# Graph layer on one core: the tensor product in packs of 18 columns in place of chunks of 54

### What does this kernel compute?

```python
edge_index = jnp.stack([src, dst])
h = jnp.maximum(_layernorm(x, axis=-1), 0.0)
x = x + _L0_gnn_ref(h, L0_gnn_Wq, L0_gnn_Wk, L0_gnn_Wv, L0_gnn_Wo, edge_index)   # attention over edges
h = jnp.maximum(_layernorm(x, axis=-1), 0.0)
x = x + _L1_gnn_ref(h, edge_weight, edge_attr_3, edge_index, L1_gnn_w1, L1_gnn_b1, L1_gnn_w2, L1_gnn_b2)

# _L1_gnn_ref: the tensor product, which the change rebuilds
R = jax.nn.relu(abs_distances[:, None] @ w1 + b1) @ w2 + b2      # (400000, 384) radial weights
Y = spherical_harmonics(rel_vec)
Fj = features[src]                                               # (400000, 32) gathered
for i, (mo, lo) in enumerate(RS):                                # RS = [(8, 0), (8, 1)]
    for j, (mi, li) in enumerate(RS):
        for k, lf in enumerate(range(abs(lo - li), lo + li + 1)):
            acc = acc + _NORM[i] * jnp.einsum('euv,ef,evi,ofi->euo', Rb[..., k], Yf, Fb, C)
out = out.at[dst].add(msg)                                       # sum over the edges of a node; dst is sorted
```

### Which lines change?

The tensor product goes by packs of 18 columns. The features lie in a ring of three buffers of one pack. The operands, sums, seeds, scans and the output copy are a pack's; so each pack has its own scan and its own store (174, not 58). The frame is no longer copied to PSUM: VectorE's rotations read it in SBUF. The sum of three is two tensor_tensors in place of one reduce. The flags of the scans stay in PSUM. In the prologue, 21 of the 32 fills of the scratch with zeros are issued by SyncE, 11 by ScalarE. The functions `evict` and `seeds` of ScalarE hold the same activations as before, for a pack.

```diff
--- before.py
+++ after.py
+TURN = 2 * PACKS
+SCANS = 4
...
+FILLS = 11
...
+                rows = a["qexp"][0:EDGES_PAD, :].rearrange("(p s) c -> p (s c)", s=SLOTS)
+                for j in range(FILLS, D):
+                    sp.dma_start(rows[:, j * SLOTS:(j + 1) * SLOTS], zeros[:, :]).then_inc(q_filled, 16)
...
-                for j in range(D):
+                for j in range(FILLS):
                     act.dma_start(rows[:, j * SLOTS:(j + 1) * SLOTS], zeros[:, :]).then_inc(q_filled, 16)
...
-        feat = [sb(f"feat{b}", [P, T, D]) for b in range(2)]
+        feat = [sb(f"feat{h}", [P, PACK, D]) for h in range(PACKS)]
         frame = [sb(f"frame{b}", [P, T, 9]) for b in range(2)]
 
-        ops = [sb(f"ops{b}", [P, T, 3 * JC]) for b in range(2)]
-        parts = sb("parts", [P, T, 3, 3 * VU])
+        ops = [sb(f"ops{b}", [P, PACK, 3 * JC]) for b in range(2)]
+        parts, back = sb("parts", [P, PACK, 3, 3 * VU]), sb("back", [P, PACK, 3, 3 * VU])
         prod = [sb(f"prod{r}", [P, SIX, JC, COLS]) for r in range(2)]
-        red = [sb(f"red{b}", [P, T, COLS]) for b in range(2)]
-        seed, run = sb("seed", [P, D, T1]), k["run"]
-        out = sb("out4", [P, T, D])
-
-        raw, new = (out[:, :, :].rearrange("p t c -> p (t c)")[:, n * 768:(n + 1) * 768].rearrange("p (x c) -> p x c", x=2) for n in range(2))
+        red = [sb(f"red{b}", [P, PACK, COLS]) for b in range(2)]
+        seed, run = sb("seed", [P, D, P1]), k["run"]
+        out = sb("out4", [P, PACK, D])
...
-        same_c = psF[:, 0:VU * T1].rearrange("p (c t) -> p c t", t=T1)
-        axes = psF[:, 0:9 * T].rearrange("p (t n i) -> p t n i", n=3, i=3)
+        same_c = psF[:, 0:VU * P1].rearrange("p (c t) -> p c t", t=P1)
...
+                        for h in range(PACKS):
+                            pool.wait_ge(feat_free, i * TURN + b * PACKS + h + 1)
+                            pool.sem_inc(chunk_begun, 1)
+                            for t in range(PACK):
+                                nc.gpsimd.indirect_dma_start(
+                                    feat[h][:, t, :], None, a["h2"],
+                                    bass.IndirectOffsetOnAxis(ap=src_i[b][:, h * PACK + t:h * PACK + t + 1].bitcast(U32), axis=0)).then_inc(feat_here[h], 16)
...
-                def show_axes(b, copies, last_use):
-
-                    act.wait_ge(axes_read, copies)
-                    nc.scalar.activation(psF[:, 0:9 * T], frame[b][:, :, :].rearrange("p t c -> p (t c)"), ACT.Copy).then_inc(axes_ready, 1)
-                    if last_use:
-                        act.wait_ge(axes_ready, copies + 1)
-                        act.sem_inc(frame_free, 1)
...
+                def store(i, j):
+
+                    act.wait_ge(scanned, i * (TURN * SCANS) + j * SCANS + SCANS + 1)
+                    act.wait_ge(stored, i * (TURN * 16) + j * 16 + 16)
+                    nc.scalar.activation(out[:, :, :], run[:, :, 1:P1].rearrange("p c t -> p t c"), ACT.Copy).then_inc(run_copied, 1)
+                    act.wait_ge(run_copied, i * TURN + j + 2)
+                    act.dma_start(a["state2"][0:EDGES_PAD, :].rearrange("(p s) c -> p (s c)", s=SLOTS)[:, bass.ds(i * (TURN * PACK * D) + j * (PACK * D), PACK * D)],
                                   out[:, :, :].rearrange("p t c -> p (t c)")).then_inc(stored, 16)
...
+                    for j in range(TURN):
+                        begun, more = not (first and j == 0), not (last and j == TURN - 1)
+                        if begun:
+                            evict(i, j - 1, SPP - 1)
+                            seeds(i, j - 1)
+                        evict(i, j, 0)
+                        if more:
+                            scalars(i, j + 1)
+                        if begun:
+                            store(i, j - 1)
+                        evict(i, j, 1)
+                        if j % PACKS == PACKS - 1 and not last:
+                            b = j // PACKS
+                            act.dma_start(src_i[b][:, :], sources[:, bass.ds(i * (2 * T) + (b + 2) * T, T)]).then_inc(src_loaded[b], 16)
+                        if more:
+                            turned(i, j + 1)
...
+                def rotate(step, i, j):
+
+                    f = feat[j % PACKS]
+                    vec.wait_ge(feat_here[j % PACKS], i * (2 * 16 * PACK) + (j // PACKS + 1) * (16 * PACK))
...
+                    for n in range(3):
                         step(v.tensor_tensor(parts[:, :, n, :].rearrange("p t (i u) -> p t i u", i=3),
+                                             f[:, :, VU:D].rearrange("p t (i u) -> p t i u", i=3),
+                                             frame_of(j, n).rearrange("p t (i o) -> p t i o", o=1).to_broadcast([P, PACK, 3, VU]), ALU.mult), hold=False)
...
+                def operands(step, i, j):
                     step.settle()
+                    vec.wait_ge(ops_copied, i * TURN + j + 1)
+                    vec.sem_inc(feat_free, 1)
+                    add_up = lambda n: v.tensor_reduce(ops[j % 2][:, :, n * JC + VU:(n + 1) * JC], parts[:, :, n, :].rearrange("p t (i u) -> p t u i", i=3),
+                                                       axis=AX.X, op=ALU.add)
+                    step(add_up(0), hold=False)
+                    step(add_up(1), hold=False)
+                    add_up(2).then_inc(turned_ready, 1)
+                def frame_of(j, n):
+                    at = j % PACKS * PACK
+                    return frame[j // PACKS % 2][:, at:at + PACK, n * 3:(n + 1) * 3]
...
+                def rotate_back(step, i, j):
+                    vec.wait_ge(sum_free, i * (TURN * SPP) + j * SPP + SPP + 2)
+                    for n in range(3):
+                        step(v.tensor_tensor(back[:, :, n, :].rearrange("p t (o u) -> p t o u", o=3),
+                                             red[j % 2][:, :, (n + 1) * VU:(n + 2) * VU].rearrange("p t (o u) -> p t o u", o=1).to_broadcast([P, PACK, 3, VU]),
+                                             frame_of(j, n).rearrange("p t (i o) -> p t i o", o=1).to_broadcast([P, PACK, 3, VU]), ALU.mult), hold=False)
+                def add_back(step, i, j):
+                    vec.sem_inc(red_free, 1)
+                    if j % PACKS == PACKS - 1:
+                        vec.sem_inc(frame_free, 1)
+                    vec.wait_ge(scanned, i * (TURN * SCANS) + j * SCANS + 1)
+                    step(v.tensor_copy(seed[:, :, 0], run[:, :, PACK]), hold=False)
+                    turn = lambda n: back[:, :, n, :].rearrange("p t x -> p x t")
+                    step(v.tensor_tensor(seed[:, VU:D, 1:P1], turn(0), turn(1), ALU.add))
+                    step(v.tensor_tensor(seed[:, VU:D, 1:P1], seed[:, VU:D, 1:P1], turn(2), ALU.add), hold=False)
+                def scan(step, i, j):
+                    flat = lambda x, lo: x[:, lo:lo + VU, :].rearrange("p c t -> p (c t)")
+                    step.settle()
+                    vec.wait_ge(seeded, i * TURN + j + 1)
+                    vec.wait_ge(flags_ready, i * TURN + j + 1)
+                    vec.wait_ge(run_copied, i * TURN + j + 1)
+                    for kind in range(SCANS):
+                        v.tensor_tensor_scan(flat(run, kind * VU), flat(same_c, 0), flat(seed, kind * VU), 0.0, ALU.mult, ALU.add).then_inc(scanned, 1)
...
-                before = {1: (0, 1), 2: (2,), 3: (3, 4), 4: (5, 6)}
-                ahead = {5: (0,), 6: (1, 2), 7: (3,), 8: (4,)}
+                        begun, more = not (first and j == 0), not (last and j == TURN - 1)
+                        products(i, j, 0)
+                        fold(i, j, 0)
+                        products(i, j, 1)
+                        if begun:
+                            rotate_back(step, i, j - 1)
+                        fold(i, j, 1)
+                        if begun:
+                            add_back(step, i, j - 1)
+                        products(i, j, 2)
+                        if more:
+                            rotate(step, i, j + 1)
+                        fold(i, j, 2)
+                        if begun:
+                            scan(step, i, j - 1)
+                        if more:
+                            operands(step, i, j + 1)
...
```

More of the change, by code:

```diff
@@ L885, in tensor_product @@
         sem = lambda name: ctx.enter_context(nc.semaphore(name))
-        T1 = T + 1
+        P1 = PACK + 1
         GC = SIX * COLS
@@ L893, in tensor_product @@
         src_i = [sb(f"src4_{b}", [P, T], I32) for b in range(2)]
-        feat = [sb(f"feat{b}", [P, T, D]) for b in range(2)]
+        feat = [sb(f"feat{h}", [P, PACK, D]) for h in range(PACKS)]
         frame = [sb(f"frame{b}", [P, T, 9]) for b in range(2)]
-        ops = [sb(f"ops{b}", [P, T, 3 * JC]) for b in range(2)]
-        parts = sb("parts", [P, T, 3, 3 * VU])
+        ops = [sb(f"ops{b}", [P, PACK, 3 * JC]) for b in range(2)]
+        parts, back = sb("parts", [P, PACK, 3, 3 * VU]), sb("back", [P, PACK, 3, 3 * VU])
```

(174 more changed lines are left out.)

### What does the profiler show before the change?

How to read it: one execution, slowest core, us unless ns; L and a number is a source line. 1 busy time by engine, 2 the same in 40 slices (tenths; PEclk the granted TensorE clock), 3 DMA queues, 4 the chain that set the end, 5 groups by cost and what they waited for, 6 DMA issues and landing times. The chain is left out here.

```text
span 8624.3 us, 73055 instructions
## 1 busy us (share of the span) xinstructions
PE 3568.3 (41%) x20408; PEld 2939.3 (34%) x20408; DVE 5224.2 (61%) x6900; ACT 1889.0 (22%) x1882; POOL 6383.8 (74%) x6677
## 2 busy tenths in 40 slices
PE   1000000000000000000028888888888888888882
PEld 0000000000000000000026777777777777777772
DVE  3234443344443444433338888888888888888883
ACT  0123333233332233322201111111111111111110
POOL 6777777777777777777667777777777777777764
PEclk8555555555555555555559999999999999999996
DMA  7334334343444344443212222222222222222220
GB/s 301 86 109 113 113 111 123 110 113 109 115 118 115 110 112 114 115 120 109 73 40 58 70 66 74 67 71 67 70 67 69 71 66 71 66 70 66 70 69 28
DMA packets 400156, 794.18 MB, mean 92 GB/s; under 512 B 164766, under 2 KB 242318, under 8 KB 388094
## 3 DMA queue, kind: packets, MB, share of 16 engines
q1 hardware_dynamic: 157528, 459.39, 18.5%
q0 software_dynamic: 213216, 166.16, 9.4%
q10 hardware_dynamic: 29382, 168.33, 4.9%
HBM read 499.75 MB, written 293.61 MB: 92 GB/s over the span
## 5 line engine op out<-in xcount | busy, mean ns | idle before, releaser
L979 POOL DMA_INDIRECT feat<-scratch_h,src x3132 | 3015.2, 963 | 974.9 <-issue 954.5
L529 POOL DMA_INDIRECT kv<-scratch_kv,src_i x3132 | 2966.7, 947 | 959.5 <-issue 959.5
L1220 DVE TENSOR_TENSOR prod<-psR,ops 128x384 f32<-128x384 f32 (+1 forms) x3132 | 1914.8, 676 | 12.1 <-PE psR L995 12.0
L1005 PE MATMUL psS<-prod,ident 128*128 128x192 f32 x11136 | 1896.2, 326 | 0.5 <-ACT red L1098 0.5
L1005 PEld LDWEIGHTS psS<-prod,ident 128*128 128x128 f32 x11136 | 1826.5, 190 | 35.8 <-issue 1.7
L790 PE MATMUL psA<-ident,tail 128*36 128x128 f32 x3 | 0.8, 413 | 3934.6 <-DVEq L815 3934.6
L790 PEld LDWEIGHTS psA<-ident,tail 128*36 128x36 f32 x3 | 0.3, 127 | 3934.8 <-DVEq L815 3934.7
L994 PE MATMUL psR<-whigh,stack 128*128 128x384 f16 x3132 | 1073.3, 343 | 276.6 <-DVE prod L1220 267.5
L995 PE MATMUL psR<-wlow,capped 128*128 128x384 f16 x3132 | 1063.3, 340 | 0.0
L680 DVE TENSOR_TENSOR qk<-psQ,kv 128x1728 f32<-128x1728 f32 x58 | 113.5, 1958 | 1558.2 <-DMA kv<-scratch_kv,src_i 1558.2
L1098 ACT ACTIVATE red<-psS,scales 128x192 f32<-128x192 f32 x522 | 219.9, 421 | 3136.7 <-PE psS L1008 3134.1
(11 more groups left out here) (253 smaller groups left out, 3847.1 us busy)
## 6 DMA issues: line engine op xcount, KB each, us to landing
w_row<-in_wT SPq DMA_DIRECT2D x232, 432.0 KB, 7.0
stack<-scratch_hid SPq DMA_DIRECT2D x174, 576.0 KB
scratch_state<-out ACTq DMA_DIRECT2D x58, 1080.0 KB
scratch_qexp<-zeros ACTq DMA_DIRECT2D x32, 1566.0 KB, 44.0
kv<-scratch_kv,src_i POOLq DMA_INDIRECT x3132
qin<-scratch_qexp SPq DMA_DIRECT2D x58, 864.0 KB, 4.4
scratch_hid<-high SPq DMA_DIRECT2D x232, 216.0 KB, 3.2
scratch_hid<-low SPq DMA_DIRECT2D x232, 216.0 KB, 3.6
```

The lines of the kernel that those rows point to most:

```text
L529: nc.gpsimd.indirect_dma_start(kv[b][:, t, :], None, a["kv"], bass.IndirectOffsetOnAxis(ap=src_i[b][:, t:t + 1].bitcast(U32), axis=0)).the ...
L979: nc.gpsimd.indirect_dma_start(feat[b][:, t, :], None, a["h2"], bass.IndirectOffsetOnAxis(ap=src_i[b][:, t:t + 1].bitcast(U32), axis=0)).t ...
L1005: nc.tensor.matmul(psS[:, 0:GC].rearrange("p (t c) -> p t c", c=COLS), ident[:, :], prod[r][:, :, j, :], start=(n == 0), stop=False)
L1220: v.tensor_tensor(to[:, :, :, lo:lo + n], psR[:, g % 2, :, frm:frm + n * JC].rearrange("p t (j u) -> p t j u", j=JC), ops[b][:, ts, x * JC ...
```

### What were the times without the change?

| what | value |
|---|---|
| time before, median of three | 8627.49 us (8623.79 to 8627.9) |
| profiled execution: its own time, its span | 8626.05 us, 8624.3 us |
| tensor product: first gather, first VectorE work on it, first products | at 4412.51, 4482.40, 4491.95 us |
| one chunk in VectorE (6014.36 to 6082.85) | 68.5 us, of which idle 6.27 for the gathered features, 2.66 for the frame in PSUM |
| a product step with its fold | 4.2 to 4.4 us |
| rotation, 128x1296 (L1191, L1237) | 1.50 us each, three per chunk and direction |
| sum of three, reduce of 128x3888 (L1248) | 4.52 us |
| scan, 128x440 (L1257) | 1.05 us each, four per chunk |
| copy of the scanned chunk, 128x1728, ScalarE (L1072) | 3.42 us |
| wait for ScalarE's Sqrt (L164), which stands behind the 32 fills | 66.8 us |
| busy: PE, DVE, ACT, POOL | 41%, 61%, 22%, 74% |

### What happened to the run time?

Change in run time: +3.6%.

The kernel with the change takes 8935.79 us (median of 8 runs, 8934.95 to 8940.6) against 8627.16 us before on the same chip: 308.6 us slower, ratio 1.036 (95% interval 1.0348 to 1.0371). The profiled execution took 8928.33 us with a span of 8926.5 us. The direction was forecast. The time was not: 8660 us was predicted with a range up to 8900.

A forecast was written before the change was run, and what follows sets the result against it. The prediction took GpSimd's gathers to set the pace, 22.8 us per 18 columns. From 8627 us it took 83 for the ends and added 122 for held-up gathers, giving 8666; it predicted 8660 us, range 8545 to 8900.

The forecast's parts named there:

- the holds: VectorE instructions with both inputs in SBUF delay GpSimd's gathers: eight more per pack, 0.5 to 1.0 us per pack, 122 us in all.
- GpSimd's gathers set the pace: Tensor product: 3132 gathers follow one another every 1.267 us, 22.8 us for 18 columns, and VectorE waits for them.
- all issue: GpSimd in the tensor product: the idle part between gathers, 954.5 us, was taken to be issue only.
- VectorE's own pack: VectorE's work on one pack was put at 22.2 us, barely below the gathers' 22.8, leaving little to absorb delays.
- If a run of such instructions held GpSimd through: Several two-SBUF-input VectorE instructions in a row block a gather throughout: over 2 us per pack, time past 8,900 us.
- The ends gain 83 us: Stage's ends: about 70 us less after the last gather (109.6 to 36 to 42), 12.71 us less wait before the scatters.
- The strongest other way: Added VectorE instructions mostly miss the gathers' starts, pace stays 22.8 us, kernel takes 8544 us; faster by over 0.2%: 0.35.

### Why was the prediction right in direction and wrong in size?

The change takes 8936 us in place of 8627, where 8660 were forecast, 8900 at most. The main cause of this time is a ring of waits between three engines, which the packs close. ScalarE copies and stores a finished pack before it evicts the sums of the running pack's second step; the copy waits for VectorE's scans, TensorE's next sums wait for the eviction, and VectorE's next products wait for TensorE. After each wait TensorE's granted clock is 0.50 (1.2 GHz) for 3.4 us or more, and its sums take longer. The ring runs at 25.03 us per pack, where 18 columns took 22.8 before. With nothing but the eviction put ahead of the store the kernel takes 8810 us, and VectorE's wait for TensorE falls from 539 to 5 us.

Right behind this limit stands a second one, of nearly the same size. VectorE instructions with both inputs in SBUF hold up GpSimd's gathers. With the frame read from PSUM again on top of the eviction's move the kernel takes 8625 us, with the sum of three as a single-input reduce as well 8546 us. It hardly shows while the ring stands: the frame in PSUM alone leaves 8931.5 us. Taken off in the order ring, frame, adds, the 390 us from 8936 down to 8546 are 125, 186 and 79. In another order the shares are others, as the 4 us for the frame alone show: the ring sets the 8936, and once it is gone the holds set the 8810.

Point by point:

- GpSimd's gathers set the pace, and VectorE waits for them: right for the kernel before. The idle time of the gathers there was not all issue, as was written, but 954.5 of 974.9 us; the other 20.4 are one wait at the start, and the 1.267 us stand. It does not hold for the changed kernel: VectorE waits 16.9 us for gathered features in all.
- "VectorE's own pack I put at 22.2 us, barely below the gathers' pace": this is the step that failed. VectorE's instructions themselves take only 21.0 us of a pack. What was put at nothing are its waits for ScalarE and TensorE, 4.0 us on average, and with them the pack measures 25.03 us. TensorE idles 3.8 us per pack behind the late eviction, and then its clock is granted at 0.50 (1.2 GHz) for 3.4 us and more, so that its sums take 6.0 us and not 4.2. VectorE stands idle 0.84 us for the eviction and 2.7 to 4.0 us for TensorE. The prediction named the small margin, and gave the case in which it is overrun no price.
- The added VectorE instructions with two SBUF inputs, six rotations and two adds, hold up gathers by 0.5 to 1.0 us per pack: right in mechanism, too small. With the ring out of the way the gathers' pace is 24.3 us per pack with all eight, 1.5 above the 22.8 of before: 23.3 without the six rotations' second SBUF input, 22.8 without the two adds' as well. So six rotations cost 1.0 us and two adds 0.45 us per pack. The forecast had 0.7 in all, 122 us, where 265 are measured (8810 to 8546). They are longer than the "about 0.5 us" that was written for each: a rotation takes 0.60 us, an add 0.95. With the ring gone this term alone would have left the forecast of 8660 about 150 us too low, still within its range and still slower than before. The Trainium skill, "SBUF — State Buffer", section "Who interferes with whom", says that a VectorE instruction with two SBUF inputs contends with a GpSimd instruction that reads SBUF, and that tensor_reduce never contends on this chip. The trace agrees with both: gathers of 1.21 to 1.65 us in place of 0.94 beside the former, and at most 0.95 us under the reduce that replaced the adds.
- If a run of such instructions held GpSimd through, the time would pass 8,900: the time came out there, but not by this. Each instruction holds a gather by itself; a gather went on 0.8 us after the first of three rotations in a row had ended.
- The ends gain 83 us: right once the ring and the holds are gone. Then the packs and the fills bring 79.4 us; 36 to 42 us were forecast from the last gather to the next work, and 40.6 are measured, and the stage starts about 12 us earlier. In the changed kernel itself VectorE is behind, and the 109.6 us of before fall only to 88.4, by 21 us and not by 70; the stage starts 16.7 us earlier.
- The strongest other way, 8544 us with the pace unharmed, is close to the 8546 us of the kernel without the ring and without the new pairs of SBUF inputs. It was forecast for another reason, that the new instructions mostly miss the gathers' starts, and that did not happen.
- The direction was right, but the term that was to bring it, the holds, is not what set the time.

### What carries over to other kernels?

Where units are made smaller, walk once around every ring of engines in program order: an engine that waits in order for late work (here a store) must not stand ahead of what the next unit needs early. While GpSimd gathers back to back, count VectorE's instructions with two SBUF inputs and keep one input in PSUM or use a reduce. When two limits lie within 3% of each other, as 25.03 and 24.3 us per pack here, the edit for the second one shows almost nothing until the first is gone, so test them in both orders and together.

### What was not expected of the hardware?

- The clock's price comes after the wait: 3.8 us without work on TensorE, then 3.4 us at 0.50, and in every third pack of the regular pattern about 6 us near 0.50. A pause of 3.83 us made 4.2 us of matmuls take 6.0 us, and in the third pack 7.3.
- A tensor_tensor of 128x432 float32 takes 0.95 us in the adds, which go through their columns turned, and 0.60 us in the rotations, which don't. That the turning is the reason was not tested. The reduce that does the work of both adds takes 1.61 us.
- A held gather has about 0.82 us left when the VectorE instruction ends (0.81 to 0.83 in nine of ten). Only a gather that starts under the instruction is held: of those in the changed kernel that were already under way when one began, none took over 0.95 us. Because VectorE's pattern repeats with each pack, the same gathers are hit: five in the pack looked at, 2.1 us together.
